# A graph layer on one Trainium2 core: cell counts summed by TensorE from one-hot picks through strided reads, with a set of reordered waits and loads

## The chip, the cores and the metric

The kernel runs on one core of a Trainium2 chip, as one launch. The metric is the device time of that launch in microseconds (us); lower is better. The times below come from whole runs of the kernel, and the profile from one more execution that was recorded.

## The reference, cut to what matters

```python
h = relu(layernorm(x))                      # x: 3125 nodes x 256
edge_index = stack([src, dst])              # 53125 edges; edge_attr: 53125 x 16
msg = concat([h[src], h[dst], edge_attr])   # the first index is the target of the sum
m = relu(msg @ mW1 + mb1) @ mW2 + mb2       # 528 -> 512 -> 256
agg = segment_sum(m, src, 3125)
u = relu(concat([h, agg]) @ uW1 + ub1) @ uW2 + ub2
out = x + (h + u)
```

## The kernel before, in words

The 3125 nodes are 25 tiles ("buckets") of 125 (`NT`, `NP`). The 53125 edges lie as 125 partitions by 425 columns (`EC`), and the columns are cut into 29 groups (`NG`): 28 of 15 columns (`GC`) and one of 5. A cell is one bucket in one group, so there are 725 cells. Edges are sorted by bucket into "records" in DRAM, four edges to a block, 256 edges to a "pair", 240 pairs in all. mW2 is multiplied into the lower half of uW1 ahead of time, so that the sum over edges runs over 512 hidden values.

There are five stages, and each engine runs its own list of instructions in the order in which the code issues them, tied to the others by semaphores:

1. Placement. VectorE makes the one-hot picks `hot[p, a, c]` (is the edge in column c of partition p in bucket a, fp16, L761). Two reductions over the columns of each group count the edges of each cell and partition (L764, L766), and a copy turns the counts into bf16 (`cells_b`, L768, which raises `cells_set`). TensorE sums them over partitions: twice with a matrix of ones (totals, L1044 and L1045) and twice with a strictly lower triangle (`before`: the counts of the partitions ahead, L1046 and L1047, which raises `cells_summed`). VectorE turns the totals into block counts and start places (L788 to L809), adds starts and counts ahead into `offset` (L815, L817), adds the own counts to get `upto` (L820), and from both works out each edge's place (L825 to L866) and the rows to scatter to (L872 to L882).
2. Beside it, the node part. For each tile: VectorE statistics (`slot`, L718: each call scales tile t+2 and takes the statistics of tile t+4), ScalarE normalises, TensorE transposes and multiplies by three weights: B (h of the edge's other end, stored to DRAM), U (the node half of the update, stored) and A (kept in SBUF). Fourteen tiles (`FRONT`) run before the groups. TensorE begins when its multiplication of mW2 with uW1 is done (L1039), after q (`q_set`, a copy by ScalarE at L602), the four cell sums, the weights (`w_loaded`) and the pieces of the edge weights and bias that SP places by eleven small DMAs (L373 to L376, `we_placed`).
3. Group stage. For each group s: VectorE makes 15 one-hots of 512 places (L898) and masked records (L910), TensorE sorts by 60 matmuls (L1085), ScalarE evacuates two banks (`stage_bank`), VectorE finishes the stage (`finish_stage(s)`, L891, two groups later), GpSimd scatters it to `records` by four indirect DMAs (L493). After 11 of the groups (`tile_after`) one whole node part of the tiles 14 to 24 follows. The buffers of one-hots, masked records and staging are double.
4. Pair loop: 240 pairs gather B, add A and the edge term, apply relu and sum into S (L1118 to L1135, L959 to L974). Half of the gathers' targets and records are in place of earlier buffers, so the loop starts when the last scatter has landed (SP, L408) and S is zeroed (L927, L936, and L630 on ScalarE).
5. Finish: counts per node, then for 25 tiles the update (L1194, L1185).

Three orderings matter. SP sends the zero fill of the tail of `records` (L379, 2.1 MB) after the eleven small DMAs. The last pair of each bucket is zeroed by 13 DMAs from SP and 12 from GpSimd, one per node tile from t = 2 to 13 there (L481), and their source `zero` lies at the start of the memory of the one-hots; so VectorE waits for all of them before group 0 (L884 to L886). In the finish, SP sends cnt_dram's store (L427), the load of uW2 (L429), ub2 (L436) and then the three loads of tile 0 (L441 to L445).

Of the kernel before, what the change touches and what calls it, by code (L numbers as in the profile page):

```python
# [6 lines left out]
def gnn_layer_kernel(nc, x, src, dst, edge_attr, mW1, mb1, mW2, mb2, uW1, ub1, uW2, ub2, out):  # L7
# [49 lines left out]

    def tile_after(s):
        for t in range(FRONT, NT):
            if s == NG - 1 - (NT - 1 - t) * (NG - 2) // (NT - 1 - FRONT):  # L60
                return t
        return None
# [9 lines left out]
    with ctx:  # L72
# [58 lines left out]
        before = carve(NP, (NP + 1) // 2).bitcast(bf16)[:, 0:NP]  # L131

        carve = carver(onehot_f)
        zero = carve(128, 2 * REC)
# [11 lines left out]
        blocks = carve(128, CELLS)  # L146

# [17 lines left out]
        cells_b = carve(NP, (CELLS + 1) // 2).bitcast(bf16)[:, 0:CELLS]  # L165
# [74 lines left out]
        x_loaded = [sem(f"x_loaded{r}") for r in range(XR)]  # L240
        we_split, we_placed, w3_loaded = sem("we_split"), sem("we_placed"), sem("w3_loaded")
# [87 lines left out]
        def banks_before(s):  # L329
            return 2 * s  # L330
# [8 lines left out]
        def _(sp):  # L339
# [28 lines left out]
            for c in range(KH):  # L368
                sp.dma_start(ub1_cols[:, c:c + 1], ub1[c * 128:(c + 1) * 128].rearrange("(p o) -> p o", o=1)
                             ).then_inc(w_loaded, 16)  # L370
# [64 lines left out]
            sp.wait_ge(cnt_stored, 16)  # L435
            sp.dma_start(ub2_rows, ub2.rearrange("(o h) -> o h", o=1).to_broadcast([NP, D])).then_inc(ub2_loaded, 16)  # L436

            def load_late(t, r, n):
# [5 lines left out]
                             ).then_inc(late_loaded[r], 16)  # L444
                sp.dma_start(cnt_rows[:, ds(NP * t, NP)], cnt_dram[ds(t, 1), :].to_broadcast([128, NP])  # L445
# [5 lines left out]
        def _(pool):  # L451
# [22 lines left out]
            for t in range(FRONT):  # L474
# [6 lines left out]
                if t >= 2 and ZSP + t - 2 < NT:  # L481
                    zero_last_pair(pool, 1, ZSP + t - 2)
# [3 lines left out]
            for s in range(NG):  # L486
                t = tile_after(s)
                if t is not None:
# [25 lines left out]
        def _(act):  # L514
# [31 lines left out]
            def node_part(t):  # L546
                if t + 4 < NT:
                    std(t + 4)
                if t + 2 < NT:
                    normalise(t + 2)  # L550
                if t + 1 < NT:
                    copy_hT(t + 1)
                act.wait_ge(B_done, t + 1)
                wait(act, B_stored, 16 * t)
                a.copy(B_sb, ps[0:NP, 1, :]).then_inc(B_set, 1)
                act.wait_ge(B_set, t + 1)
                act.dma_start(B_dram[t * NP:(t + 1) * NP, :], B_sb).then_inc(B_stored, 16)
                act.wait_ge(U_done, t + 1)
                wait(act, U_stored, 16 * t)
                a.copy(U_sb, ps[:, 3, 0:KH * NP]).then_inc(U_set, 1)  # L560
                act.wait_ge(U_set, t + 1)
                act.dma_start(U_dram[t, :, :], U_sb).then_inc(U_stored, 16)
                act.wait_ge(A_done, t + 1)
                if t == FRONT:
                    act.wait_ge(places_done, 1)
                a.copy(A[:, t, 0, :], ps[0:NP, 2, :])
# [662 lines left out]
```

## Time and profile before

| | |
|---|---|
| median of 3 runs | 1300.57 us (1295.79 to 1301.27) |
| the profiled execution | 1299.64 us, span 1298.0 us |
| PE busy | 1207.2 us, 93% |
| VectorE (DVE) busy | 1111.7 us, 86% |
| ScalarE (ACT) busy | 739.9 us, 57% |
| GpSimd (POOL) busy | 699.4 us, 54% |
| TensorE clock granted, mean | 0.978 of 2.4 GHz |

Times in all rows are microseconds from the start of the span unless marked ns. PE is TensorE, PEld its weight loads. A timeline row gives the start and the length of an instruction or of a run of like instructions, then engine, line, operation, what it writes from what it reads, the shape, the count, and in brackets how long the engine sat idle before it and what ended that. Ends of matmuls are modelled, so the distance of two starts says more than a length. In the chain of waits, each piece of time is put down to what the end of the execution waited for.

### The profile page before, as it was taken

How to read it: one execution, taken by the hardware profiler on the slowest of the kernel's cores; microseconds unless marked ns; L12 is line 12 of the kernel's file. 1: busy time of each engine (PE TensorE's matmuls, PEld its weight loads, DVE VectorE, ACT ScalarE, POOL GpSimd, SP SyncE). 2: the span in 40 equal slices, each digit the busy share in tenths (PEclk: the TensorE clock that was granted, in tenths of full speed). 3: DMA queues.
4: the chain of work that ended last, by engine and by line, in shares of the span. 5: the costliest groups of instructions: out<-in, count | busy, mean ns of one | idle time of the engine just before them, and what ended most of it. 6: DMA issues, size and time to landing. Idle time of an engine off the chain costs nothing.

```text
span 1298.0 us, 29686 instructions
## 1 busy us (share of the span) xinstructions
PE 1207.2 (93%) x6878; PEld 805.6 (62%) x6879; DVE 1111.7 (86%) x1960; ACT 739.9 (57%) x2101; POOL 699.4 (54%) x669
## 2 busy tenths in 40 slices
PE   4589699999986999999999999999999999979998
PEld 2355578878773555555555555555555555469997
DVE  7999699999984999999999999999999999744553
ACT  1245355455554767777777777777777777523232
POOL 1184187777766666666666666666666666400000
PEclk9799899999996999999999999999999999999999
DMA  5444233332336777676767677666777768856300
GB/s 162 112 138 132 83 103 118 119 123 102 122 104 197 197 196 195 194 195 196 194 195 194 189 201 194 194 195 189 202 193 195 197 193 173 162 140 179 102 22 26
DMA packets 120587, 204.97 MB, mean 158 GB/s; under 512 B 20381, under 2 KB 80788, under 8 KB 120538
## 3 DMA queue, kind: packets, MB, share of 16 engines
q0 software_dynamic: 44256, 142.09, 39.5%
q1 hardware_dynamic: 65606, 45.22, 12.6%
q10 hardware_dynamic: 10676, 17.05, 4.3%
q8 instruction: 26, 0.43, 0.2%
q14 instruction: 23, 0.19, 0.0%
HBM read 164.63 MB, written 39.52 MB: 157 GB/s over the span
## 4 chain that ended last, share of the span: by engine, by line
PE 73%; DVE 8%; issue 7%; DMA 5%; POOL 4%; POOLq 1%; ACT 1%; SPq 0%; DVEq 0%; ACTq 0%
PE ps L1118 17%; PE ps L1129 15%; PE ps L1120 8%; PE ps L1194 7%; PE ps L1085 6%; PE ps L1133 5%; PE ps L1135 4%; DVE S L898 3%; PE ps L1185 3%; PE ps L1107 2%; PE ps L1109 2%; POOL records L493 2%; DMA mid<-B_dram,w_node 1%; POOLq L335 1%; DMA mid<-B_dram,rec 1%
## 5 line engine op out<-in xcount | busy, mean ns | idle before, releaser
L1118 PE MATMUL ps<-A,selT 125*128 x960 | 379.4, 505 | 3.5 <-ACT x_ring L639 1.9
L967 DVE TENSOR_TENSOR mid<-ps,mid 128x1024 f32<-128x1024 f32 x240 | 293.8, 1224 | 25.2 <-DMA mid<-B_dram,rec 10.3
L507 POOL DMA_INDIRECT mid<-B_dram,w_node x240 | 231.7, 966 | 139.9 <-DVE hid_lo L974 96.7
L507 POOL DMA_INDIRECT mid<-B_dram,rec x240 | 233.0, 971 | 129.7 <-DVE hid_lo L974 79.5
L1118 PEld LDWEIGHTS ps<-A,selT 125*128 125x128 f32 x960 | 184.7, 194 | 135.6 <-issue 112.7
L1129 PE MATMUL ps<-hid,sel 128*125 128x512 f32 x480 | 245.8, 594 | 0.0
L637 ACT CAST selT<-ps 128x256 fp32r<-128x256 f32 x240 | 89.3, 372 | 205.6 <-PE ps L1109 185.1
L959 DVE TENSOR_TENSOR S<-S,ps 125x512 f32 x240 | 164.9, 687 | 37.6 <-PE ps L1129 34.1
L493 POOL DMA_INDIRECT records<-mid,block_row x114 | 155.2, 1362 | 73.9 <-DVE mid L891 46.2
L1120 PE MATMUL ps<-w_edge,eT 128*128 128x512 bf16 x480 | 188.8, 393 | 0.0
L1085 PE MATMUL ps<-tiles,S 125*128 125x208 bf16 x1690 | 156.5, 254 | 26.4 <-DVE tiles L910 13.3
L1085 PEld LDWEIGHTS ps<-tiles,S 125*128 125x128 bf16 x1690 | 150.1, 98 | 32.6 <-issue 32.2
L648 ACT ACTIVATE hid_hi<-mid 128x512 fp32r<-128x512 f32 x240 | 151.5, 631 | 23.6 <-DVE mid L967 18.5
L974 DVE SCALAR_TENSOR_TENSOR hid_lo<-mid,hid_hi 128x512 fp32r<-128x512 f32 x240 | 164.2, 684 | 0.6 <-ACT hid_hi L648 0.4
L898 DVE TENSOR_SCALAR S<-iotaq,S 125x512 bf16<-125x512 f16 (+1 forms) x425 | 148.4, 419 | 10.8 <-DMA records<-S 10.5
L649 ACT ACTIVATE hid<-mid 128x512 f32<-128x512 f32 x240 | 147.5, 615 | 0.0
L1120 PEld LDWEIGHTS ps<-w_edge,eT 128*128 128x128 bf16 x480 | 46.8, 97 | 131.7 <-issue 131.7
L1133 PE MATMUL ps<-hid_hi,sel 128*125 128x512 f32 x240 | 114.8, 478 | 1.0 <-ACT hid_hi L648 1.0
L1129 PEld LDWEIGHTS ps<-hid,sel 128*125 128x125 f32 x480 | 89.6, 187 | 22.3
L646 ACT CAST sel<-selb 128x256 fp32r<-128x256 bf16 x240 | 102.7, 428 | 0.0
L1194 PE MATMUL ps<-mid,w_in 128*128 128x125 f32 x800 | 94.8, 277 | 4.2 <-DVE late L1012 3.4
L1135 PE MATMUL ps<-hid_lo,sel 128*125 128x512 f32 x240 | 96.1, 400 | 2.2 <-DVE hid_lo L974 2.0
(200 smaller groups left out, 1697.3 us busy)
## 6 DMA issues: line engine op xcount, KB each, us to landing
rec<-records SPq DMA_DIRECT2D x120, 66.0 KB
w_node<-records SPq DMA_DIRECT2D x120, 66.0 KB
B_dram<-rec ACTq DMA_DIRECT2D x25, 250.0 KB
U_dram<-selb ACTq DMA_DIRECT2D x25, 250.0 KB, 5.2
late<-U_dram SPq DMA_DIRECT2D x25, 250.0 KB
mid<-B_dram,rec POOLq DMA_INDIRECT x240
mid<-B_dram,w_node POOLq DMA_INDIRECT x240
mid<-in_edge_attr_dram SPq DMA_DIRECT2D x28, 117.2 KB
```

The source lines that it names most:

```text
L493: gp.indirect_dma_start(records[:, :], bass.IndirectOffsetOnAxis(ap=block_row[:, s, k:k + 1], axis=0), staged[:, s % 2, k, :], None).then_ ...
L507: nc.gpsimd.indirect_dma_start(g[:, s % RING, u, :], None, B_dram[:, :], bass.IndirectOffsetOnAxis(ap=rec_i[s][:, u, 0:1], axis=0)).then_i ...
L898: last = v.tensor_scalar(onehot[:, r, k, 0:128 * SETS[s]], iotaq[0:NP, 0:128 * SETS[s]], q_f[:, GC * s + k:GC * s + k + 1], None, ALU.is_e ...
L959: v.tensor_tensor(row, row, S_ps[s % 2], ALU.add).then_inc(S_added, 1)
L967: v.tensor_tensor(g[:, s % RING, :, :], z_ps[s % 2], g[:, s % RING, :, :], ALU.add).then_inc(z_summed, 1)
L974: v.scalar_tensor_tensor(hid_lo[:, s % 2, :], g[:, s % RING, 1, :], 0.0, hid_hi[:, s % 2, :].bitcast(f32), ALU.max, ALU.subtract).then_inc ...
L1085: last = mm(o, onehot[:, r, i, k * 128:(k + 1) * 128], masked[:, r, i, :], start=i == 0, stop=i == c - 1)
L1118: mm(z_ps[b][:, u, :], selT[0:NP, b, u, :], A[:, ds(k, 1), n, :].rearrange("p t h -> p (t h)"), start=n == 0, stop=False)
L1120: last = mm(z_ps[b][:, u, :], eT[:, b, u, :], w_edge[:, :], start=False, stop=True)
L1129: mm(S_ps[b], sel[:, b, 0, 0:NP].bitcast(f32), hid[:, b, :], start=False, stop=True).then_inc(pair_done, 1)
L1133: mm(S_ps[b], sel[:, b, 1, 0:NP], hid_hi[:, b, :], start=True, stop=False)
L1194: last = mm(ps[:, 3, c * NP:(c + 1) * NP], w_upd[:, k, c * 128:(c + 1) * 128], ST[:, k, 0:NP], start=k == 0, stop=k == KH - 1)
```

## The change

- Cell counts. The two reductions, the copy and `cells_b` go. `cells_set` now follows the one-hot picks. TensorE reads `hot` itself: for every column offset c of a group it takes the 29 (or, from c = 5 on, 28) columns c, c+15, c+30... of 17 or 8 buckets as one moving operand, and adds the 15 matmuls up in PSUM. That is done for three left sides, ones (totals), `before` and a new `up_to` (is_ge), each for both halves of the cells: 90 matmuls in place of 4. `cells_summed` follows the totals, `ends_summed` the rest, and VectorE waits for it ahead of L815. `upto` comes from PSUM by six operations in place of one.
- The node part is cut into three (B, U, A), and the parts are spread over the groups by `parts_after`: about one part after each group, the last tile's three after the last group.
- `zero` moves behind `blocks`, into the memory of the second one-hot buffer; VectorE's wait for the zeroed rows moves to group 1. GpSimd zeroes two last pairs for each tile, so t = 2 to 7.
- SP sends the bias rows ahead of the edge weights, TensorE waits for each where it is used, and ub1 has its own semaphore.
- `finish_stage(NG - 2)` moves ahead of the memset of S. GpSimd's work on the last tile moves behind the last scatter.
- In the finish: uW2 loads ahead of the store of the counts, and ub2 behind the first two loads of tile 0.

```diff
+    PARTS = [(t, p) for t in range(FRONT, NT) for p in range(3)]
+    def parts_after(s):
+        n = len(PARTS) - 3
+        return [part for i, part in enumerate(PARTS) if s == (i * (NG - 1) // n if i < n else NG - 1)]
...
-        zero = carve(128, 2 * REC)
         src_i = carve(NP, EC).bitcast(i32)
...
         blocks = carve(128, CELLS)
+        zero = carve(128, 2 * REC)
...
             sp.wait_ge(we_split, 1)
+            for k in range(3):
+                sp.dma_start(bias3[k:k + 1, :], we_b[k][DE:DE + 1, :]).then_inc(bias_placed, 16)
             for k in range(NSLOT):
                 sp.dma_start(w_edge[k * DE:(k + 1) * DE, :], we_b[k % 3][0:DE, :]).then_inc(we_placed, 16)
-            for k in range(3):
-                sp.dma_start(bias3[k:k + 1, :], we_b[k][DE:DE + 1, :]).then_inc(we_placed, 16)
...
+            sp.wait_ge(z_summed, NPAIR)
+            sp.wait_ge(transposed, NPAIR)
+            sp.dma_start(w_out, uW2.rearrange("(k p) h -> p k h", p=128)).then_inc(out_loaded, 16)
             sp.wait_ge(cnt_set, 1)
             sp.dma_start(cnt_dram[:, :], cnt_sb).then_inc(cnt_stored, 16)
-            sp.wait_ge(transposed, NPAIR)
-            sp.dma_start(w_out, uW2.rearrange("(k p) h -> p k h", p=128)).then_inc(out_loaded, 16)
...
-            sp.wait_ge(cnt_stored, 16)
-            sp.dma_start(ub2_rows, ub2...).then_inc(ub2_loaded, 16)
...
+                if isinstance(t, int) and t == 0:
+                    sp.dma_start(ub2_rows, ub2...).then_inc(ub2_loaded, 16)
+                    sp.wait_ge(cnt_stored, 16)
                 sp.dma_start(cnt_rows[:, ds(NP * t, NP)], cnt_dram[ds(t, 1), :]...
...
-                if t >= 2 and ZSP + t - 2 < NT:
-                    zero_last_pair(pool, 1, ZSP + t - 2)
+                if t >= 2:
+                    for i in range(ZSP + 2 * (t - 2), min(ZSP + 2 * (t - 1), NT)):
+                        zero_last_pair(pool, 1, i)
...
                 t = tile_after(s)
-                if t is not None:
+                if t is not None and t < NT - 1:
                     node_part(t)
                     low_A(t - 1)
...
+            node_part(NT - 1)
+            low_A(NT - 2)
             low_A(NT - 1)
...
             for a in range(NT):
                 last = v.tensor_scalar(hot[:, a, :], bucket_h, float(a), None, ALU.is_equal)
-            link(last)
-            cells_ag = blocks[0:NP, :].rearrange("p (a g) -> p a g", g=NG)
-            v.tensor_reduce(cells_ag[:, :, 0:NG - 1], hot[...], AX.X, ALU.add)
-            link(v.tensor_reduce(cells_ag[:, :, NG - 1:NG], hot[...], AX.X, ALU.add))
-            v.tensor_copy(cells_b, blocks[0:NP, :]).then_inc(cells_set, 1)
+            last.then_inc(cells_set, 1)
...
             dve.wait_ge(upd_done, KH)
+            dve.wait_ge(ends_summed, 1)
...
-            link(v.tensor_tensor(upto[:, :, 1:], offset..., cells_b..., ALU.add))
+            for k, a0, a1, summed in ((0, 0, AC, 5), (1, 0, AC, 5), (2, 0, AC, 5), (3, 0, A0 - 3 * AC, 5),
+                                      (3, A0 - 3 * AC, AC, 0), (4, 0, AC, 0)):
...
+                last = v.scalar_tensor_tensor(upto_ag[:, k, a0:a1, :], starts_ag[...], float(BLK), from_ps..., 
+                                              ALU.mult, ALU.add)
+            link(last)
...
-            dve.wait_ge(tail_zeroed, 16)
-            dve.wait_ge(zeroed[0], 16 * ZSP)
-            dve.wait_ge(zeroed[1], 16 * (NT - ZSP))
...
                 wait(dve, sets_done, banks_before(s - 1))
+                if s == 1:
+                    dve.wait_ge(tail_zeroed, 16)
+                    dve.wait_ge(zeroed[0], 16 * ZSP)
+                    dve.wait_ge(zeroed[1], 16 * (NT - ZSP))
...
+            finish_stage(NG - 2)
             dve.wait_ge(masked_set, NG)
             for r in range(2):
                 dve.wait_ge(xh_stored[r], 16 * ((NT - 1) // 2))
             v.memset(S_flat[:, 2 * Q0:], 0.0).then_inc(S_zeroed, 1)
-            finish_stage(NG - 2)
             finish_stage(NG - 1)
...
-            mm(ps[:, 4, 0:C0], onesb[0:NP, :], cells_b[:, 0:C0], start=True, stop=True)
-            mm(ps[:, 6, 0:C1], onesb[0:NP, :], cells_b[:, C0:], start=True, stop=True)
-            mm(ps[0:NP, 6, 256:256 + C1], before, cells_b[:, C0:], start=True, stop=True)
-            mm(ps[0:NP, 7, 0:C0], before, cells_b[:, 0:C0], start=True, stop=True).then_inc(cells_summed, 1)
+            def add_cells(o, lhs, a0, a1):
+                c_last = EC - GC * (NG - 1)
+                for c in [0] + list(range(c_last, GC)) + list(range(1, c_last)):
+                    n = NG if c < c_last else NG - 1
+                    last = mm(o.rearrange("p (a g) -> p a g", g=NG)[:, :, 0:n], lhs,
+                              hot[:, a0:a1, c:c + GC * (n - 1) + 1:GC], start=c == 0, stop=c == c_last - 1)
+                return last
+            add_cells(ps[:, 4, 0:C0], ones_h, 0, A0)
+            add_cells(ps[:, 1, 0:C1], ones_h, A0, NT).then_inc(cells_summed, 1)
+            add_cells(ps[0:NP, 7, 0:C0], before, 0, A0)
+            add_cells(ps[0:NP, 6, 256:256 + C1], before, A0, NT)
+            add_cells(ps[0:NP, 5, 0:C0], up_to, 0, A0)
+            add_cells(ps[0:NP, 6, 0:C1], up_to, A0, NT).then_inc(ends_summed, 1)
...
-            pe.wait_ge(w_loaded, 16 * (3 + KH))
-            pe.wait_ge(we_placed, 16 * (NSLOT + 3))
+            pe.wait_ge(w_loaded, 16 * 3)
+            pe.wait_ge(totals_read, 1)
...
             for s in range(NG):
                 group(s)
-                if tile_after(s) is not None:
-                    node_part(tile_after(s))
+                for t, p in parts_after(s):
+                    node_part(t, p)
```

## Rows read from the trace of the kernel before

**Rows 1.** Busy time by window: window, length, busy by engine, granted clock, DMA share, GB/s.
```profile
28.00:31.40 3.40, 0.00 (x0) 0.00 (x0) 3.37 (x4) 1.24 (x3) 0.72 (x1) 1.00 0.40 154
...
33.00:42.00 9.00, 0.00 (x0) 0.00 (x0) 8.76 (x16) 1.67 (x5) 0.72 (x1) 0.50 0.06 15
```

**Rows 2.** Timeline of VectorE from 19 to 48 us: counts, totals, offsets.
```profile
19.45 11.09 DVE L764 TENSOR_REDUCE S<-hot_t 125x700 f32<-125x10500 f16 x1
...
36.15 0.69 DVE L788 TENSOR_SCALAR S<-ps 128x493 f32<-128x493 f32 x1
...
44.93 1.05 DVE L815 SCALAR_TENSOR_TENSOR tiles<-S,ps 125x493 f32<-125x493 f32 x1
45.89 0.58 DVE L817 SCALAR_TENSOR_TENSOR tiles<-S,ps 125x232 f32<-125x232 f32 x1
46.52 0.91 DVE L820 TENSOR_TENSOR tiles<-tiles,mid 125x725 f32<-125x725 f32 x1
```

**Rows 3.** Timelines of TensorE and ScalarE, 29 to 43 us.
```profile
31.45 0.37 PE L1044 MATMUL ps<-mid,onesb 125*128 125x493 bf16 x1 [3.68 <-DVE mid L768]
31.66 0.26 PE L1045 MATMUL ps<-mid,onesb 125*128 125x232 bf16 x1
...
42.17 0.65 PE L1053 MATMUL ps<-ident,hid 125*128 125x125 f32 x2 [9.95 <-issue]
...
29.10 0.16 ACT L602 COPY q_upd<-ps 128x4 f32<-128x4 f32 x1 [0.40 <-ACT selb L599]
```

**Rows 4.** Timeline of VectorE: a contiguous and a strided form, twice.
```profile
37.17 0.54 DVE L790 TENSOR_SCALAR S<-S 128x725 f32<-128x725 f32 x1
37.74 0.82 DVE L791 TENSOR_SCALAR S<-S 128x725 f32<-128x725 f32 x1
...
47.46 0.92 DVE L822 TENSOR_TENSOR tiles<-tiles 125x725 f32<-125x725 f32 x1
48.41 3.27 DVE L825 TENSOR_TENSOR hot_t<-hot_t,tiles 125x725 f16<-125x725 f16 x1
```

**Rows 5.** Timelines of TensorE and VectorE where the groups begin.
```profile
141.54 0.42 PE L1074 MATMUL ps<-bias,onesb 3*125 3x512 bf16 x1
...
146.12 4.03 DVE L898 TENSOR_SCALAR S<-iotaq,S 125x512 bf16<-125x512 f16 x15 [10.46 <-DMA records<-S]
...
152.65 12.20 PE L1085 MATMUL ps<-tiles,S 125*128 125x208 bf16 x120 [10.50 <-DVE tiles L910]
```

**Rows 6.** Busy time by window in the middle of the group stage, columns as in group 1.
```profile
233.00:300.00 67.00, 62.41 (x574) 54.05 (x575) 66.20 (x177) 35.13 (x119) 51.84 (x39) 1.00 0.35 117
```

**Rows 7.** Timelines of TensorE, VectorE and GpSimd at the end of the groups.
```profile
369.95 0.38 PE L1053 MATMUL ps<-ident,hid 125*128 125x125 f32 x2
...
375.83 6.41 PE L1085 MATMUL ps<-tiles,S 125*128 125x208 bf16 x70
...
379.53 4.33 DVE L927 MEMSET S<- 128x5120 f32 x1 [3.65 <-issue]
383.77 0.31 DVE L891 SCALAR_TENSOR_TENSOR mid<-mid 128x16 int32<-128x16 f32 x2
...
378.69 0.96 POOL L493 DMA_INDIRECT records<-mid,block_row  x1 [0.30 <-issue]
...
392.75 0.96 POOL L493 DMA_INDIRECT records<-mid,block_row  x1 [0.70 <-issue]
```

**Rows 8.** The chain of waits from 1141 to 1153 us, cut to two pieces.
```profile
1144.48 5.87 DMA late<-cnt_dram
...
1152.69 5.18 PE ps L1194 x32
```

**Rows 9.** Timelines of SP and TensorE there.
```profile
1142.28 0.38 SPq L429 DMA_DIRECT2D w_node<-in_L_gnn_uW_dram  x1
...
1144.05 3.83 PE L1194 MATMUL ps<-mid,w_in 128*128 128x125 f32 x32 [0.72 <-ACT mid L662]
```

More of the change, by code:

```diff
@@ L130, in gnn_layer_kernel @@
         x_more = [carve(NP, D) for _ in range(4)]
-        before = carve(NP, (NP + 1) // 2).bitcast(bf16)[:, 0:NP]
+        before, up_to = (carve(NP, (NP + 1) // 2).bitcast(f16)[:, 0:NP] for _ in range(2))
+        ones_h = carve(NP, 64).bitcast(f16)
         carve = carver(onehot_f)
-        zero = carve(128, 2 * REC)
         src_i = carve(NP, EC).bitcast(i32)
@@ L240, in gnn_layer_kernel @@
         x_loaded = [sem(f"x_loaded{r}") for r in range(XR)]
+        ends_summed, totals_read = sem("ends_summed"), sem("totals_read")
+        bias_placed, ub1_loaded = sem("bias_placed"), sem("ub1_loaded")
         we_split, we_placed, w3_loaded = sem("we_split"), sem("we_placed"), sem("w3_loaded")
@@ L544, in copy_hT, with node_part @@
                        ).then_inc(hT_set, 1)
[L546 to L566, printed above, removed]
-                a.copy(A[:, t, 1, :].bitcast(f32), ps[0:NP, 2, :]).then_inc(A_set, 1)
+            def node_part(t, p):
+                if p == 0:
+                    if t + 4 < NT:
+                        std(t + 4)
+                    if t + 2 < NT:
+                        normalise(t + 2)
+                    if t + 1 < NT:
+                        copy_hT(t + 1)
+                    act.wait_ge(B_done, t + 1)
+                    wait(act, B_stored, 16 * t)
+                    a.copy(B_sb, ps[0:NP, 1, :]).then_inc(B_set, 1)
+                    act.wait_ge(B_set, t + 1)
+                    act.dma_start(B_dram[t * NP:(t + 1) * NP, :], B_sb).then_inc(B_stored, 16)
+                elif p == 1:
+                    act.wait_ge(U_done, t + 1)
+                    wait(act, U_stored, 16 * t)
+                    a.copy(U_sb, ps[:, 3, 0:KH * NP]).then_inc(U_set, 1)
+                    act.wait_ge(U_set, t + 1)
+                    act.dma_start(U_dram[t, :, :], U_sb).then_inc(U_stored, 16)
+                else:
+                    act.wait_ge(A_done, t + 1)
+                    if t == FRONT:
+                        act.wait_ge(places_done, 1)
+                    a.copy(A[:, t, 0, :], ps[0:NP, 2, :])
+                    a.copy(A[:, t, 1, :].bitcast(f32), ps[0:NP, 2, :]).then_inc(A_set, 1)
             def stage_bank(s, b):
@@ L616, in _ @@
                     piece2(1)
-                node_part(t)
+                for p in range(3):
+                    node_part(t, p)
             for s in range(NG):
@@ L624, in _ @@
                     piece2(s + 2)
-                if tile_after(s) is not None:
-                    node_part(tile_after(s))
+                for t, p in parts_after(s):
+                    node_part(t, p)
             act.wait_ge(sets_done, 2 * (NG - 1))
@@ L741, in _ @@
             v.memset(identb[:, 128:130], 1.0)
+            v.memset(ones_h, 1.0)
+            v.tensor_scalar(up_to, iota1[0:NP, 0:NP], part1[0:NP, :], None, ALU.is_ge)
             link(v.tensor_scalar(before, iota1[0:NP, 0:NP], part1[0:NP, :], None, ALU.is_gt))
@@ L999, in finish @@
                     stage(t + 1)
+                if isinstance(t, int) and t == 0:
+                    dve.wait_ge(ub2_loaded, 16)
                 wait(dve, late_loaded[r], 48 * n + 48)
@@ L1088, in group @@
                         last.then_inc(sets_done, 1)
-            pe.wait_ge(w_loaded, 16 * (3 + KH))
-            pe.wait_ge(we_placed, 16 * (NSLOT + 3))
+            pe.wait_ge(w_loaded, 16 * 3)
+            pe.wait_ge(totals_read, 1)
             transpose_h(0)
             for t in range(FRONT):
-                node_part(t)
+                for p in range(3):
+                    node_part(t, p)
             pe.wait_ge(ended_set, 1)
@@ L1099, in _ @@
                 group(s)
-                if tile_after(s) is not None:
-                    node_part(tile_after(s))
+                for t, p in parts_after(s):
+                    node_part(t, p)
             def transposes(j, s):
@@ L1148, in _ @@
             pe.wait_ge(order_done, 1)
+            pe.wait_ge(we_placed, 16 * NSLOT)
             transposes(0, 0)
```

70 lines of the change are left out of this document (38 added, 32 removed).

## The prediction

> **What bounds the kernel now.** I read the page's busy shares first (they stand in the table under the profile): TensorE is busy 93% of the time and VectorE 86%, so no engine's total says what an edit of a few microseconds is worth. Next the chain of waits, in order of time, for which engine is late last in each stage. The pair loop, from 398 to 1138 us, is not touched by the change and I leave it as it is. What the change touches is the first 146 us (placement), the group stage up to 398 us, and some 15 us between the pair loop and the finish.
>
> Placement. VectorE reduces the picks for 11.1 us, and some 16 us later reads TensorE's totals at 36.15 [rows 2]. TensorE's sums come at 31.45, after 3.68 us without work, so it was free at 27.77; ScalarE's copy of q, for which it also has to wait, ends at 29.26 [rows 3]. This is the first thing to see: with the reductions gone, the picks are done at 19.45, but the sums can't begin before 29.3. Group 0 then waits for GpSimd: VectorE sat idle 10.46 us before 146.12, until a DMA into `records` had landed, the last of the zeroings. TensorE ends its first fourteen tiles at about 142 and begins group 0 at 152.65 [rows 5].
>
> Group stage. In its middle VectorE is busy 66.20 of 67 us and TensorE 62.41 [rows 6], so VectorE sets the pace there, whatever the chain says of TensorE, and the stage shifts with the start of VectorE's group 0. At its end neither does: VectorE idles 3.65 us, then clears S for 4.33 us, only then finishes the stages of groups 27 and 28, and the last scatter goes out at 392.75 [rows 7].
>
> **The change part by part.**
>
> The removed reductions. 11.1 us of reduction, 0.3 for the last group and 0.5 for the copy go from VectorE: about 11.9 us. They are not 11.9 us of gain, as what comes next on that chain waits for TensorE.
>
> The new sums. One sweep over the picks is 15 matmuls for 17 buckets and 15 for 8, in columns 25 x 425 = 10625. At the rate of two contiguous matmuls, 493 columns in 31.66 - 31.45 = 0.21 us [rows 3], a sweep is 4.4 us and three are 13.3 us. But these columns lie 30 bytes apart, and no TensorE row reads such an operand. The low end is the contiguous rate. The nearest strided rows are VectorE's: the same 725 elements took 0.54 us contiguous and 0.82 us when read with a stride, and adding to just these picks, read and written at 30 bytes, took 3.27 us against 0.92 for a contiguous addition [rows 4]. That is 1.5 times and 3.6 times as long. The second is also a strided write of 2-byte elements, which the new matmuls don't do. I take 2 times: the first ratio holds some 0.1 us of fixed time in both rows (without it 1.6), and TensorE wants a column in 0.42 ns where the strided VectorE row takes 1.1 ns an element, so it will be hit harder than VectorE. The range keeps 1 to 3.6. A sweep is then 8.9 us and the three 26.6 us.
>
> The Trainium skill says of this ("SBUF — State Buffer", section "Specifications (TRN2)") that SBUF is read in 16-byte lines, that two accesses to a line are needed for the full rate, and that each step to a new line pays a penalty. By that rule every column here pays, which speaks against this change; the sum by it is my case of 2 times, by the contiguous row it is the first rival below.
>
> The clock is not a term: it was granted at 1.00 from 28 to 31.4 us and fell to 0.50 only in the idle stretch after the old sums [rows 1]. With the new sums following at 29.3, TensorE has no such stretch. That also saves the cold start of tile 0, which I count as nothing since VectorE paces that part.
>
> What it does to VectorE. At 2 times, the totals are there at 29.3 + 8.9 + 0.2 = 38.4, where VectorE read them at 36.15: 2.2 later. Its chain from there to L815 is unchanged, so it arrives at 47.2. It now waits there for `ends_summed`, which comes at 29.3 + 26.6 + 0.2 = 56.1; L815 began at 44.93 [rows 2]: 11.2 later. Queued behind this wait are the scans and the statistics (`slot`) of the tiles from 5 on, so the node part moves by as much, and TensorE's tile 0, which began at 42.17 [rows 3], starts at 56.1. `upto` by six operations: L815 and L817 give (1.05 - 0.58) / (493 - 232) = 1.8 ns a column, so 1.3 us and some 0.07 for each of six, 1.8 in all, in place of 0.91 [rows 2]: 0.9 later. Together 12.1. VectorE's front work ended at 146.12 - 10.46 = 135.66; it will end at 147.8. The two constants made before the ids arrive are hidden by the wait for the ids, and if not cost 0.3.
>
> The wait for the zeroed rows, moved to group 1 and fed earlier, no longer holds group 0. GpSimd does two zeroings for each tile now, some 1.5 us more each, for t = 2 to 7, where its tensor operations already wait on VectorE; covered by the slack of its tiles, and if the cover fails the node part moves by 1 to 3 us, which is in the range. So group 0 begins at 147.8 against 146.12: **1.7 later**. TensorE's front, gated by the moved slots, ends at about 154, as the masked records of group 0 arrive; it was 152.65 [rows 5].
>
> The bias ahead of the edge weights and ub1's own semaphore: TensorE is busy with the sums by then, so nothing; without that cover they would have been worth a part of the idle time before 42.17 [rows 3].
>
> The node part in thirds. It takes no work away. In the middle VectorE is the bound, with 0.8 us idle in 67 [rows 6], so I count nothing there (0 to 3 in all). At the end it counts: before group 27 lay a whole tile, from 369.95 to 375.83, 5.9 us [rows 7]; now a third of it, so TensorE ends group 27 some 3.9 us earlier, at 377.4 instead of 381.3. With `finish_stage` ahead of the memset, its stage is finished at about 379 instead of 383.8. GpSimd's scatters of group 26 end at 378.69 + 0.96 = 379.7 [rows 7]; then come four of 0.96 + 0.30 us, to 384.8, and group 28's two, whose stage follows the memset at 383.8, the last one starting at 386.1 instead of 392.75. The work of tile 24 on GpSimd, 2 us, no longer lies between: it now follows the last scatter while that lands. The gather waits for both, which end within 2 us of each other. **6.5 earlier**; the bounds are 2 (GpSimd's last work or ScalarE's clearing of S then late) and 7.
>
> The finish. The counts of tile 0 were sent at 1144.48 behind 512 KB of uW2, ub2, U and xh, and took 5.87 us to land [rows 8]; uW2 had been sent at 1142.28 [rows 9]. Now uW2 goes ahead at about 1138.4, with the last sum of the loop, and the counts follow at 1143.4, right when their store has landed. They land at some 1147. TensorE ended the update of tile 0 at 1147.9 [rows 9] and needs VectorE's addition of 0.7 after it, so tile 1 can begin at 1148.8 instead of 1152.69 at the best, and with less idle time before it the 5.18 us that it took [rows 8] may come down to the 3.8 of tile 0. **4 earlier**, bounds 1 and 5.5.
>
> Sum against the profiled execution: 1299.64 + 1.7 - 6.5 - 4.0 = 1290.8. That execution lies 0.9 below the median of the runs shown and inside their spread of 5.5, so I forecast 1291.
>
> **The rivals.**
>
> Full rate. The strided operand costs nothing. Totals at 33.9, ends at 42.8, when VectorE would arrive at 42.9: no wait. VectorE is 2.1 earlier, less 0.9 for `upto`: 1.2 earlier, and the idle 10.46 goes too. Group 0 starts at 134.5, TensorE's front ends at 141, as the records arrive. 1299.64 - 11.6 - 6.5 - 4 = 1277.5. For it: no row of TensorE shows a loss by the layout of an operand, and its port is not VectorE's. Against it: both strided rows of VectorE [rows 4].
>
> The end of the stage gives nothing. Doubled reads, and the gather waits for GpSimd's last work or ScalarE instead. 1299.64 + 1.7 - 1 - 4 = 1296. For it: three engines end within some microseconds there. Against it: each of them gets its input earlier.
>
> Slower than before. The read is as slow as VectorE's strided addition, 3.6 times [rows 4]: the three sweeps take 48 us, end at 77.3, VectorE is 32.4 + 0.9 later, group 0 starts at 169, 22.9 later than before, less 10.5: 1312. It decides from 2.7 times on: there the front loses the 10.5 us that the two other ends bring. For it: it is the one row with just this operand. Against it: most of that row may be its 2-byte writes.
>
> **How the numbers follow.** Doubled reads with the gain at the end 0.50, full rate 0.27, doubled reads without that gain 0.12, slower 0.11. Predicted 1291. The range leaves out the slower case and the edge of the fast one: 1274 to 1299. What a measurement of this kernel can tell from no change is about 0.5%, here 6.5 us, so faster means below 1294.1. The full rate is wholly in it, the likeliest case for nine tenths: 0.27 + 0.46 + 0.01 = 0.74. The rest of the two doubled cases lies within: 0.15. Slower 0.11.
>
> **What would show it.** In the profile after: the distance of two starts in a sweep, 0.41 us for 493 columns if doubled, 0.21 if not; VectorE's idle time before L815's successor, about 9 us with TensorE as its end if doubled, none if not; VectorE's first one-hot of the groups, 147.8 or 134.5, with no wait for a DMA; the last scatter 6.5 us earlier relative to that; the start of the update's tile 1 at about 11 us after the loop's last sum instead of 14. The prediction is wrong if a sweep isn't near 8.9 us, if VectorE's group work gets longer (by GpSimd's work at other places beside it), or if the pair loop changes its length of 740 us.

## The result and the profile after

| | before | after |
|---|---|---|
| median of 4 runs each | 1300.92 us (1295.79 to 1302.24) | 1329.93 us (1328.98 to 1330.81) |
| span of the profiled execution | 1298.0 us | 1329.1 us |
| TensorE busy | 1207.2 us, 93% | 1266.8 us, 95% |
| VectorE busy | 1111.7 us, 86% | 1098.2 us, 83% |
| TensorE clock granted, mean | 0.978 | 0.963 |

The changed kernel is slower: the ratio is 1.023, with a 95% interval of 1.0202 to 1.0259. I had forecast 1291 us. TensorE is busy for 59.6 us more and VectorE for 13.5 us less: the work did move, and became several times as large on the way. In a later series the kernel before once took 2460.52 us, nearly twice its other times; that execution stands in no comparison here.

The timeline of TensorE after the change, at the new sums. This answers to [rows 3], where four matmuls ended all of it within a microsecond of 31.45.

```profile
30.38 56.81 PE L1074 MATMUL ps<-hot_t,S 125*128 125x493 f16 x90 [1.24 <-ACT q_upd L619]
87.01 0.60 PE L1088 MATMUL ps<-ident,hid 125*128 125x125 f32 x2
```

The sums follow ScalarE's q, as forecast, and last from 30.38 to 87.01: 56.6 us for 3 x 10625 = 31875 columns, or 1.78 ns a column. The prediction put the contiguous rate at 13.3 us, and by that the strided read takes 4.26 times as long. (Worked out again from [rows 3], 10625 columns at 0.21 us for 493 are 4.5 us a sweep and 13.6 for three, so 4.2 times.) I had taken 2 times (26.6 us) and bounded it by 3.6. TensorE's weight loads in the same stretch, one for each matmul:

```profile
30.38 0.12 PEld L1074 LDWEIGHTS ps<-hot_t,S 125*128 125x128 f16 x2 [2.06 <-ACT q_upd L619]
31.24 0.12 PEld L1074 LDWEIGHTS ps<-hot_t,S 125*128 125x128 f16 x1 [0.74 <-issue]
32.09 0.12 PEld L1074 LDWEIGHTS ps<-hot_t,S 125*128 125x128 f16 x1 [0.73 <-issue]
32.93 0.13 PEld L1074 LDWEIGHTS ps<-hot_t,S 125*128 125x128 f16 x1 [0.72 <-issue]
```

They are 0.85 us apart, where the prediction asked for 0.41 or 0.21 (all but the first of these matmuls have 476 columns, not 493). Busy time by window (columns as in [rows 1], with the granted clock third from the end):

```profile
28.00:31.00 3.00, 1.76 (x4) 0.30 (x3) 0.00 (x0) 1.47 (x6) 0.09 (x1) 1.00 0.56 182
31.00:60.00 29.00, 29.00 (x43) 6.37 (x42) 8.38 (x19) 1.66 (x6) 1.36 (x2) 0.52 0.36 94
60.00:90.00 30.00, 29.45 (x54) 10.90 (x53) 2.66 (x7) 1.42 (x4) 0.00 (x0) 0.50 0.00 0
90.00:110.00 20.00, 19.19 (x80) 11.00 (x78) 19.69 (x19) 6.93 (x15) 6.97 (x5) 0.92 0.24 72
```

TensorE counts as busy throughout, and yet its clock falls to 0.50, that is 1.2 GHz, and rises again only after the sums. In steps of one microsecond it was 0.95 from 31 to 32 us and 0.50 from there on. The weight loads before and after that fall stand equally far apart, so here the clock is not what sets the pace.

VectorE's timeline shows who waits. The first and second row here answer to the totals and to L815 of [rows 2], the third and fourth, `upto` in six operations, to L820. The last row answers to VectorE's first one-hot in [rows 5], and the two ahead of it show the waits for tiles of x.

```profile
49.48 0.67 DVE L802 TENSOR_SCALAR S<-ps 128x493 f32<-128x493 f32 x1 [25.17 <-PE ps L1074]
...
87.30 1.09 DVE L831 SCALAR_TENSOR_TENSOR tiles<-S,ps 125x493 f32<-125x493 f32 x1 [28.95 <-PE ps L1074]
...
88.95 0.42 DVE L842 SCALAR_TENSOR_TENSOR tiles<-S,ps 125x145 f32<-125x145 f32 x1
...
89.29 1.48 DVE L842 SCALAR_TENSOR_TENSOR tiles<-S,ps 125x145 f32<-125x145 f32 x5
...
160.67 0.43 DVE L724 BATCH_NORM_STATS2 stat<-S 125x6 f32<-125x256 f32 x1 [1.31 <-DMA S<-in_x_dram]
167.01 0.43 DVE L724 BATCH_NORM_STATS2 stat<-S 125x6 f32<-125x256 f32 x1 [5.45 <-DMA S<-in_x_dram]
182.26 1.92 DVE L922 TENSOR_SCALAR S<-iotaq,S 125x512 bf16<-125x512 f16 x7
```

VectorE idles 25.17 us for the totals and 28.95 us for `ends_summed`. L831 begins at 87.30, where L815 began at 44.93 [rows 2]. The wait of 10.46 us for the zeroed rows [rows 5] is gone, and the groups begin at 182.26 instead of 146.12: 36.1 us later.

At the end of the group stage, VectorE and GpSimd, against [rows 7] (L911 finishes a stage, L952 clears S):

```profile
417.10 0.19 DVE L911 SCALAR_TENSOR_TENSOR mid<-mid 128x16 int32<-128x16 f32 x1 [4.81 <-ACT mid L603]
418.31 4.33 DVE L952 MEMSET S<- 128x5120 f32 x1 [1.02 <-issue]
422.55 0.11 DVE L911 SCALAR_TENSOR_TENSOR mid<-mid 128x8 int32<-128x8 f32 x1
```

```profile
422.94 0.96 POOL L505 DMA_INDIRECT records<-mid,block_row  x1 [0.58 <-DVE mid L911]
427.76 0.95 POOL L505 DMA_INDIRECT records<-mid,block_row  x1 [3.87 <-issue]
```

`finish_stage(27)` now stands ahead of the memset, as the change says. But between group 28's two scatters GpSimd idles for 3.87 us that the profile puts down to nothing. From VectorE's first one-hot to the last scatter it took 392.75 - 146.12 = 246.6 us before and 427.76 - 182.26 = 245.5 us now: 1.1 us gained.

The finish, timelines of SP and TensorE and the chain of waits, against [rows 9] and [rows 8]:

```profile
1172.67 0.38 SPq L436 DMA_DIRECT2D w_node<-in_L_gnn_uW_dram  x1
```

```profile
1178.40 5.46 PE L1237 MATMUL ps<-mid,w_in 128*128 128x125 f32 x32 [0.72 <-ACT mid L680]
```

```profile
1177.90 4.97 DMA late<-cnt_dram
...
1185.29 3.81 PE ps L1237 x32
```

uW2 is sent 3.6 us ahead of the store of the counts, the counts land in 4.97 instead of 5.87 us, and tile 1 takes 3.81 instead of 5.18. The update of tile 0 is longer, 5.46 us in place of 3.83, but runs while the counts are on their way. From the last sum of the loop (1141.27 before, 1175.63 now) to the end it takes 153.5 us instead of 156.7: about 3.3 gained. From last scatter to last sum, the loop takes 747.9 us instead of 748.5.

The sum over the span is then +36.1 (placement) - 1.1 (end of the stage) - 0.7 (loop) - 3.3 (finish) = +31.0, against 1329.1 - 1298.0 = 31.1.

### The profile page after: what moved, and what is told of

Same layout as the page of the kernel before. It is cut to its first block, busy times and chain, and to the rows that moved or that the text cites. A ratio compares the mean times of both kernels' runs of the same rounds, so it can differ in the third digit from the quotient of the medians.

```text
span 1329.1 us, 29865 instructions
## 1 busy us (share of the span) xinstructions
PE 1266.8 (95%) x6964; PEld 824.3 (62%) x6965; DVE 1098.2 (83%) x1964; ACT 740.6 (56%) x2101; POOL 701.0 (53%) x669
## 4 chain that ended last, share of the span: by engine, by line
PE 85%; DMA 6%; issue 3%; DVE 2%; POOL 2%; ACT 1%; POOLq 1%; SPq 0%; DVEq 0%; ACTq 0%
PE ps L1160 16%; PE ps L1171 15%; PE ps L1126 12%; PE ps L1162 8%; PE ps L1237 6%; PE ps L1175 5%; PE ps L1074 4%; PE ps L1177 4%; PE ps L1228 3%; PE ps L1149 2%; PE ps L1151 2%; PE ps L1099 2%; PE ps L1106 2%; PE ps L1114 1%; DMA mid<-B_dram,w_node 1%
## 5 line engine op out<-in xcount | busy, mean ns | idle before, releaser
L1237 PEld LDWEIGHTS ps<-mid,w_in 128*128 128x128 f32 x800 | 94.7, 195 | 3.4 <-ACT mid L680 2.2
```

The costliest lines, as they stand in the source:

```text
L1237: last = mm(ps[:, 3, c * NP:(c + 1) * NP], w_upd[:, k, c * 128:(c + 1) * 128], ST[:, k, 0:NP], start=k == 0, stop=k == KH - 1)
```

## The experiments

**Only the counting undone.** The theory was that the strided sums alone make the kernel slower and that the rest of the change gains. So the changed kernel got the old reductions and four matmuls back, with everything else of the change kept ("the sibling" from here on).

```diff
-            last.then_inc(cells_set, 1)
+            link(last)
+            link(v.tensor_reduce(cells_ag[:, :, 0:NG - 1], hot..., AX.X, ALU.add))
+            link(v.tensor_reduce(cells_ag[:, :, NG - 1:NG], hot..., AX.X, ALU.add))
+            v.tensor_copy(cells_b, blocks[0:NP, :]).then_inc(cells_set, 1)
...
-            add_cells(ps[:, 4, 0:C0], ones_h, 0, A0)
...
+            mm(ps[:, 4, 0:C0], onesb[0:NP, :], cells_b[:, 0:C0], start=True, stop=True)
```

> The changed kernel with the old cell counts back (two reductions on VectorE, a bf16 copy, four matmuls); all the other edits stay. My theory is that the whole loss lies in the 90 strided matmuls: then VectorE's first one-hot of the groups comes at 135.7 us where it was 146.1 before and 182.3 after, TensorE's front is as before, and the run takes about 1285 us (10.5 saved at the front, 1.1 in the stage, 3.3 in the finish, as the changed kernel's trace has the last two). Rival: some of the 31 us come from the other edits (GpSimd's doubled zeroings, the thirds of the node part); then it stays at 1300 or above.

Measured: 1285.74 us (1283.61 to 1287.44), a ratio to before of 0.9907, 95% interval 0.9879 to 0.9935: a gain of about 1%, small but clear of the noise. It is 44.2 us faster than the kernel with the new counts, or 45.1 by the spans of the profiled executions. Its rows at the start of the groups, VectorE first:

```profile
138.25 4.02 DVE L918 TENSOR_SCALAR S<-iotaq,S 125x512 bf16<-125x512 f16 x15
```

```profile
377.87 0.96 POOL L505 DMA_INDIRECT records<-mid,block_row  x1 [0.61 <-DVE mid L907]
382.60 0.95 POOL L505 DMA_INDIRECT records<-mid,block_row  x1 [3.77 <-issue]
```

The groups begin 44.0 us earlier than with the new counts (138.25 against 182.26): all but 1.1 us of the difference between the two spans lies ahead of group 0. The one-hots were expected at 135.7, so they come 2.6 us late, which the waits for tiles of x explain (see the next section). The idle of nearly 4 us ahead of the last scatter is there without the new counts as well, so it comes with the rest of the change.

**Only the counting done.** The kernel before with the new sums and nothing else.

```diff
-            v.tensor_copy(cells_b, blocks[0:NP, :]).then_inc(cells_set, 1)
+            last.then_inc(cells_set, 1)
...
+            dve.wait_ge(ends_summed, 1)
...
+            add_cells(ps[:, 4, 0:C0], ones_h, 0, A0)
...
+            add_cells(ps[0:NP, 6, 0:C1], up_to, A0, NT).then_inc(ends_summed, 1)
```

> The kernel before with only the new cell counts. If the counts alone are the loss, VectorE's L815 starts at 87 us here too, and the first one-hot at about 182 if the last zeroing has landed by then. It should not have: GpSimd's zeroing of t = 13 follows TensorE's fourteenth tile, which moves to about 190, so the first one-hot at about 196 and 1345 to 1350 us. Rival (the loss needs the other edits too): near 1310.

Measured: 1340.74 us (1339.57 to 1343.46), ratio 1.0339 (1.0311 to 1.0367). TensorE, then VectorE:

```profile
29.35 56.81 PE L1054 MATMUL ps<-hot_t,S 125*128 125x493 f16 x90 [1.45 <-ACT q_upd L603]
```

```profile
186.79 4.03 DVE L904 TENSOR_SCALAR S<-iotaq,S 125x512 bf16<-125x512 f16 x15 [9.87 <-DMA records<-S]
```

The same 56.81 us. VectorE still waits 9.87 us for the zeroed rows: these hang on GpSimd's node tiles, which moved back with everything else. The run is 4 us and more better than I had expected, and the group start 9 us: the last zeroing landed earlier than I had worked out. By the two halves, the rest of the change is worth 1 - 0.9907 = 0.9%, and the counting costs 3.4% alone; the two together give 2.3%, so they add up within 0.2%.

**The same sums from a contiguous operand.** What is slow could be the 90 matmuls, the sums in PSUM or the read. Here VectorE makes the picks a second time, from ids put in the order of the column offset, and TensorE reads those in runs of 29 or 28 columns that lie side by side. Matmuls, left sides, outputs and order stay.

```diff
+            link(v.tensor_copy(perm_h[:, split:EC]..., by_col[:, c_last:GC, :]))
+            for a in range(NT):
+                last = v.tensor_scalar(run[:, a, :], perm_h, float(a), None, ALU.is_equal)
...
-                              hot[:, a0:a1, c:c + GC * (n - 1) + 1:GC], start=c == 0, stop=c == c_last - 1)
+                              run[:, a0:a1, at:at + n], start=c == 0, stop=c == c_last - 1)
```

> The changed kernel with one thing different: VectorE copies the bucket numbers once in an order by offset within the group (three copies of 425 elements in all), makes a second set of 25 picks from that copy in the memory of run_t, and TensorE reads runs of 29 or 28 picks next to each other. The 90 matmuls, their column counts, sums in PSUM and outputs with gaps are the same. Theory (the distance of 30 bytes costs): a matmul of 493 columns every 0.21 us, the 90 in 13.4 us instead of 56.6, granted clock 1.00 throughout, VectorE at its offsets at about 43 us instead of 87, 1284 us. Rival 1 (the gaps in the output or summing in place costs): 90 matmuls in about 56 us still, 1330 us. Rival 2 (the fall of the granted clock to 0.50 costs, for another reason than the reads): about 27 us, 1297 us.

Measured: 1284.83 us (1281.28 to 1287.34), ratio 0.9889 (0.9854 to 0.9923). TensorE, then VectorE:

```profile
29.57 14.71 PE L1085 MATMUL ps<-run_t,S 125*128 125x493 f16 x90 [1.24 <-ACT q_upd L620]
44.11 0.37 PE L1099 MATMUL ps<-ident,hid 125*128 125x125 f32 x2
```

```profile
19.80 4.60 DVE L791 TENSOR_SCALAR run_t<-S 125x425 f16<-125x425 f16 x25
...
34.62 0.67 DVE L812 TENSOR_SCALAR S<-ps 128x493 f32<-128x493 f32 x1 [5.19 <-PE ps L1085]
...
44.38 1.10 DVE L841 SCALAR_TENSOR_TENSOR tiles<-S,ps 125x493 f32<-125x493 f32 x1 [0.89 <-PE ps L1085]
```

Ninety matmuls in 14.54 us instead of 56.6. What differs for TensorE is the layout of the operand; the granted clock, at 1.00 from 31.00 to 44.10 us, differs too, but by the 0.85 us on both sides of the clock's fall above, and by the test matmuls below, it isn't what the strided sums wait for. So the layout of the operand is the cause. The run also shows what the idea is worth when the read is contiguous. This kernel and the sibling end within 1 us of each other, and their intervals overlap. VectorE is rid of 11.9 us, but pays 4.6 us for the second picks and some 0.7 for the ordered ids, and then idles 5.19 and 0.89 us for TensorE, which can't begin before q at 29.3.

**The price of the layout by itself.** Behind the last work of the kernel before, TensorE got test matmuls of 493 columns, one run of six for each stride, with twenty contiguous ones between. The operand is S, filled with ones.

```diff
+            for _ in range(20): mm(ps[:, 5, 0:493], one, Sb[:, 0:493], start=True, stop=True)
+            for i in range(6): mm(ps[:, 6 + i % 2, 0:493], one, Sb[:, 0:15*492+1:15], start=True, stop=True)
...
+            for i in range(24): mm(ps[:, 6, 0:493], one, Sb[:, 0:15*492+1:15], start=i == 0, stop=i == 23)
```

> The kernel before with a row of matmuls added behind its last output, on TensorE alone and on memory that VectorE has set to ones: six each of 493 two-byte columns at distances of 1, 2, 4, 7, 8, 9, 12, 15, 16 and 32 elements, with 20 contiguous ones between them to keep the clock up; then six of runs of 29 in rows 425 apart, six of 476 contiguous ones with gaps in the output as in the change, and 24 at distance 15 summed in one place. Their results are not used. Theory: 0.21 us each up to 7 or 8 elements (16 bytes), 0.87 us at 15, the same whether the clock is granted at 1.00 or 0.50, and 0.21 for runs and for gaps. My prediction's case, twice as long, would show 0.41 at 15 while the clock is at 1.00. Rival: the gaps take 0.87 and the distances do not.

Rows of its timeline of TensorE (strides of 1, 4, 8 and 15 two-byte elements, then rows of 29 side by side that lie 425 apart, gaps in the output, and 24 at a stride of 15 summed in one bank). Below each pattern stand the contiguous matmuls that follow it; their start ends its time.

```profile
1330.98 1.41 PE L1212 MATMUL ps<-S,onesb 125*128 125x493 bf16 x6
1332.23 4.33 PE L1213 MATMUL ps<-S,onesb 125*128 125x493 bf16 x20
...
1341.87 2.78 PE L1216 MATMUL ps<-S,onesb 125*128 125x493 bf16 x6
1344.47 4.35 PE L1217 MATMUL ps<-S,onesb 125*128 125x493 bf16 x20
...
1359.06 5.36 PE L1220 MATMUL ps<-S,onesb 125*128 125x493 bf16 x6
1364.24 5.85 PE L1221 MATMUL ps<-S,onesb 125*128 125x493 bf16 x20
...
1390.91 5.45 PE L1226 MATMUL ps<-S,onesb 125*128 125x493 bf16 x6
1396.18 6.94 PE L1227 MATMUL ps<-S,onesb 125*128 125x493 bf16 x20
...
1424.64 1.51 PE L1232 MATMUL ps<-S,onesb 125*128 125x493 bf16 x6
1425.99 4.33 PE L1233 MATMUL ps<-S,onesb 125*128 125x493 bf16 x20
...
1430.16 1.41 PE L1234 MATMUL ps<-S,onesb 125*128 125x476 bf16 x6
1431.40 4.33 PE L1235 MATMUL ps<-S,onesb 125*128 125x493 bf16 x20
1435.57 21.32 PE L1236 MATMUL ps<-S,onesb 125*128 125x493 bf16 x24
```

A second kernel of the same build took the strides between these and 4-byte elements:

```diff
+            for i in range(6): mm(ps[:, 6 + i % 2, 0:493], one, Sb[:, 0:5*492+1:5], start=True, stop=True)
...
+            for i in range(3): mm(ps[:, 6 + i % 2, 0:493], onef, Sf[:, 0:4*492+1:4], start=True, stop=True)
```

> The kernel before with test matmuls of 493 columns added behind its last work, in runs of one pattern each. If the cost of a strided read goes by how many 16-byte pieces of SBUF a row crosses (1.78 ns for each, with a floor of 0.21 us a matmul): stride 3 of 2-byte elements (6 bytes) 0.33 us, 5 (10 bytes) 0.55, 6 (12 bytes) 0.65; 4-byte elements contiguous at least 0.21 for each pass, and at stride 4 or more 0.88 for each pass. If it goes by whether the read is strided at all, with steps: 3 at 0.43 as 4 (8 bytes) was, 5 and 6 at 0.88.

```profile
1330.01 2.12 PE L1212 MATMUL ps<-S,onesb 125*128 125x493 bf16 x6
1331.96 4.33 PE L1213 MATMUL ps<-S,onesb 125*128 125x493 bf16 x20
...
1365.04 5.36 PE L1222 MATMUL ps<-S,ident 125*128 125x493 f32 x6
1370.22 4.35 PE L1223 MATMUL ps<-S,onesb 125*128 125x493 bf16 x20
```

The start of a run to the start of the next one, divided by its six recorded matmuls (of 4-byte elements the program has three, and each is recorded as two, so one of them takes twice the time in the table):

| bytes from column to column | us for 493 columns |
|---|---|
| 2 (contiguous) | 0.208 |
| 4 | 0.218 |
| 6 | 0.325 |
| 8 | 0.433 |
| 10 | 0.54 |
| 12 | 0.648 |
| 14 | 0.757 |
| 16 | 0.863 |
| 18 to 64 (five strides, 30 bytes among them) | 0.82 to 0.89 |
| 4-byte elements at 4 / 8 / 16 / 60 bytes | 0.413 / 0.433 / 0.863 / 0.83 |

From 4 to 16 bytes the time grows by 0.108 us for each 2 bytes and then stays between 0.82 and 0.89. A row of 493 columns at a distance of b bytes touches 493 x b / 16 pieces of 16 bytes; the steps are then 0.863 / 493 = 1.75 ns for each piece, with a floor of 0.21 us for 2-byte elements. The times for 6, 10 and 12 bytes are within 0.01 us of what the piece theory had said beforehand; the theory of steps is out, as is any that puts a plain "strided" surcharge on the read. 4-byte elements contiguous took 0.413 where I had allowed anything from 0.21; at 16 bytes they cost the same 0.863 as 2-byte ones. Rows of 29 that lie side by side take 0.225, so contiguous runs of that length cost little. The output with a gap after every 28 columns takes 0.207 (1.24 / 6) for 476 columns, close to the full rate, and summing 24 in one bank leaves the strided read at 0.89 (21.32 / 24). So neither the gaps nor the summing is the cause.

**What the idle time ahead of the last scatter is.** Three kernels, all the sibling with waits added. First the last memset of S, held until the even groups' scatters have landed:

```diff
+            dve.wait_ge(scattered[0], 16 * sum(SETS[s] for s in range(NG) if s % 2 == 0))
             v.memset(onehot_f[:, 0:Q0], 0.0).then_inc(S_zeroed, 1)
```

> The kernel with the other edits and the old counts, and VectorE's last memset of the one-hot buffer held back until group 28's scatters have landed. In that kernel GpSimd sat idle 3.77 us before its last scatter, where my sum had 0.3, and went on 1.0 us after this memset had ended. Theory: the memset holds GpSimd up; then the last scatter goes out 3.5 us earlier and the run takes 1282 us. Rival: something else on GpSimd's own side (its instructions or its DMA rings); then the 3.8 us stay, and 1286 us.

```profile
382.49 0.96 POOL L505 DMA_INDIRECT records<-mid,block_row  x1 [4.11 <-issue]
```

1284.87 us, ratio 0.9893 (0.9864 to 0.9922): the idle stays (4.11 us) although the memset now begins only after it, at 385.90, so the memset is not the cause. Next ScalarE's store of U of the last tile, which shares the DMA engines:

```diff
+                    if t == NT - 1:
+                        act.wait_ge(scattered[0], 16 * sum(SETS[s] for s in range(NG) if s % 2 == 0))
                     act.dma_start(U_dram[t, :, :], U_sb).then_inc(U_stored, 16)
```

> The sibling version (cell counts on VectorE, 1285 us), with one edit: ScalarE's second store of tile 24 (U) is held until the even groups' scatters, group 28's among them, have landed. If the stores of the last tile, which share the DMA engines with group 28's first scatters, are what keeps GpSimd idle for 3.8 us ahead of its last scatter: that idle falls to about 0.7, the last scatter goes out near 379.3 (it was 382.6) and the run takes about 1282.5, unless the loop then waits for the held store. If the stores have nothing to do with it: the last scatter stays near 382.6 with its 3.8 of idle, and the run stays at 1285 or loses a little to the later store.

```profile
375.90 0.96 POOL L505 DMA_INDIRECT records<-mid,block_row  x1 [0.57 <-DVE mid L909]
380.51 0.96 POOL L505 DMA_INDIRECT records<-mid,block_row  x1 [3.64 <-issue]
```

1287.09 us, ratio 0.9893 (0.9857 to 0.9929). The last scatter is 2.1 us earlier, but so is the scatter ahead of it; the groups began at 135.99 instead of 138.25, and this execution's longest wait for an x tile was 1.48 us, where the sibling's was 5.24. The idle itself is 3.64, against 3.77: holding U changes next to nothing. Last both stores, with the same wait ahead of B's:

> The sibling version with both of ScalarE's stores of tile 24 (B and U) held until the even groups' scatters have landed, where the run before held only U and left the idle ahead of the last scatter at 3.64 us. If it was the remaining store (B) that keeps GpSimd idle: that idle falls to under 1 us. If it is something of GpSimd's own queue of scatters, which here go out 1.27 us apart: it stays between 3.3 and 4.2 us. The run itself may lose up to 3 us either way, since ScalarE stands at the held stores and the gathers wait for B.

```profile
377.81 0.96 POOL L505 DMA_INDIRECT records<-mid,block_row  x1 [0.62 <-DVE mid L909]
380.48 0.95 POOL L505 DMA_INDIRECT records<-mid,block_row  x1 [1.70 <-issue]
```

It ran once: 1289.02 us, and the kernel before 1294.69 beside it. With B's store out of the way as well the idle falls from 3.77 to 1.70 us, between what the two theories said. So some 2 us of it go when both stores are held, and as U's alone did next to nothing, B's is the one that matters; this rests on one execution, and B's store wasn't held alone. What holds the remaining 1.7, and why a scatter has to wait at all, stays open. As an edit it is worth nothing, since ScalarE then stands 7 us at the store and the gathers wait for B.

## Why the prediction was wrong

- **The strided read: the step that failed.** "I take 2 times" for operands 30 bytes apart. Measured 4.2 times: 56.6 us for the three sweeps and not 26.6, a term 30.0 us too small. (Of these, 0.6 are a slip in the contiguous rate: 13.3 where its own rows give 13.6.) I had carried over the ratios of VectorE's strided rows [rows 4], and written in the same paragraph that TensorE, which wants a column in 0.42 ns, would be hit harder. As a time the same rows would have warned me: the strided addition takes (3.27 - 0.92) / 725 = 3.2 ns an element more than the contiguous one. If half of that were the read, which no run shows, 1.6 ns would be about 4 times TensorE's 0.42 ns; measured were 1.78. Here the ratio from the slower reader was no upper bound for the faster one. The test matmuls show the price, 1.75 ns for each 16-byte piece: at 30 bytes apart every column touches a piece of its own.
- **The rule of the Trainium skill** ("SBUF — State Buffer", section "Specifications (TRN2)": 16-byte lines, two accesses to a line for the full rate, each new line a penalty) pointed the right way and is borne out in kind: the time goes by 16-byte lines, and grows until each column has its own. I had read it as my case of 2 times. Its "two" is not enough for TensorE's 2-byte columns: with two columns to a line (8 bytes apart) the runs show 0.433 us, half the contiguous rate, and with four to a line (4 bytes apart) 0.218. For 4-byte elements two to a line do nearly suffice, 0.433 against 0.413.
- **The rival that came true in kind** is the one called slower, with 3.6 times and 1312 us. Its mechanism and its place are those of the trace, and its point of decision, 2.7 times, is passed. Its chance of 0.11 rested on "most of that row may be its 2-byte writes"; the reads alone are worse than that row. By the prediction's own working, with 56.6 for the sweeps, it would have been 1291 + 30 = 1321.
- **From L831 to group 0.** I had 147.8 - 56.1 = 91.7 us, measured 182.26 - 87.30 = 95.0. VectorE waits 6.8 us for x tiles in it (1.31 and 5.45), where the kernel before waited 0.4, and I had not counted that. But its own instructions there add up to 85.8 us, against 87.9 before (44.93 to 135.66), although `upto` is longer; this I hadn't counted either, and the net is the 3.3. The waits aren't due to the new counts: the sibling shows one of 5.24 us, and the kernel with only the new counts none above 1.44. Which of the other edits brings them stays open. With q 1.1 us later as well, the miss of 34.5 us at group 0 is 30.0 + 1.1 + 3.3.
- **`upto`** was to be 0.9 later: L842's six operations take 1.9 in place of 0.91, so 1.0.
- **The wait for the zeroed rows** is gone, as forecast, and no other DMA holds group 0. With only the counting changed, it stands at 9.87 us, so the moving of it is what helped.
- **The clock** "is not a term". The reason given was wrong: it fell to 0.50 although TensorE had no idle stretch, and stayed there until about 92 us, so tile 0 began at the low clock all the same. The same sums from contiguous runs, with the same 1.24 us of idle ahead of them, kept the clock at 1.00. That the clock cost nothing all the same is luck: the strided sums take longer than contiguous ones do even at 0.50. The test matmuls show both sides: a strided matmul takes 0.86 to 0.89 us at a granted clock of 0.97 and of 0.50.
- **The end of the stage** was to bring 6.5 and brought 1.1. `finish_stage(28)` began 240.3 us after the first one-hot, where I had 237.7; and its second scatter came 5.2 us after that, where I had 2.3. The second part is the idle time of the last three experiments, some 2 us of which go when both stores are held. Of the first, 2 us are that the stage of group 27 was finished at 234.8 us after the first one-hot and not at 232.9, whose cause stays open.
- **The finish** was to bring 4 and brought 3.3. The counts of tile 0 went out 2.3 us after the loop's last sum, where I had 2.1, but took 4.97 us to land, where I had 3.6. So tile 1 began 1.8 us earlier than before by that measure (9.7 us after the last sum, not 11.4), and I had 3.9. Its own update, at 3.81 instead of 5.18, gave the other 1.4, which the forecast had only as a possibility. So that 3.3 lies near 4 is in part luck. (The "11 instead of 14" of the prediction counts from 1138.4, where it puts the loop's last sum; the chain ends that sum at 1141.27.)
- **The loop** was to stay unchanged, and did within 0.7 us.

The rest of the change, without the new counts, gains: 11.8 us against the kernel before on the same chip (1297.56, the median of its six runs without the one of 2460.52, to 1285.74), and 14.0 by the spans of the profiled executions (1298.0 to 1284.0). Of those 14.0, 7.9 us lie ahead of group 0 (146.12 to 138.25). The wait of 10.46 us for the zeroed rows is gone; the waits for x are 5.9 us longer, and VectorE's own instructions between L815 and group 0 3.4 shorter.

## What to carry to other kernels

Before work is moved to TensorE, look at how far apart the columns of its moving operand (the one that streams through, here the picks) lie: 2-byte columns up to 4 bytes apart ran at its rate here, and beyond that it paid 1.75 ns for each 16 bytes it crossed, up to that for every column. For an operand that several sweeps read, writing it once in the order of reading is cheap: here 4.6 us of VectorE brought 56.6 us down to 14.5. And a cost known only by a ratio on another engine should be turned into a time for each element, and the range left open upwards where the engine that reads is the faster one.

## What the runs showed of the hardware

TensorE's clock fell while the engine was shown as busy without a gap. Two windows of the test kernel, in its strided run of 24 and in the contiguous ones ahead of the first test:

```profile
1440.00:1445.00 5.00, 5.00 (x7) 0.71 (x6) 0.00 (x0) 0.00 (x0) 0.00 (x0) 0.50 0.00 0
```

```profile
1325.00:1330.00 5.00, 5.00 (x14) 1.87 (x13) 0.00 (x0) 0.00 (x0) 0.00 (x0) 0.52 0.00 0
```

The first touches seven strided matmuls in 5 us at 0.50; over their whole run, these take 21.32 / 24 = 0.89 us each, hardly more than the 5.18 / 6 = 0.86 us of the run at 1359.06, whose window had a clock of 0.97. In the second, the clock had been low since TensorE's 27.76 us without work, and fourteen contiguous matmuls fit in 5 us, 0.36 us each where they take 0.21 at full clock. So here the low clock cost a contiguous read some 40% of its speed and a read of one column per 16 bytes next to nothing. The strided run of 4-byte elements at 1365.04, with the same 0.86 us for each recorded matmul, kept the clock at 1.00; why the two differ stays open. In the changed kernel the clock came back by itself: 0.92 in the 20 us after the sums.
